# Four heads' scores at a time in two halves of the keys, batches written out, and the routing tables joined to the dense stage

**Profiler page.** The page is one execution under the profiler, slowest core; times in us unless marked ns, Lnnn a source line. Parts: engine busy times, 40 slices in busy tenths (PEclk is TensorE's granted clock), DMA queues, the critical chain, the costliest instruction groups (busy, mean ns, idle before and its releaser), DMA issues. The chain is left out here.

```text
span 2505.3 us, 39432 instructions
## 1 busy us (share of the span) xinstructions
PE 2253.1 (90%) x13564; PEld 1581.1 (63%) x13565; DVE 1216.8 (49%) x2072; ACT 936.2 (37%) x1523; POOL 535.5 (21%) x574
## 2 busy tenths in 40 slices
PE   6899999987893899999848999999869997999995
PEld 4777777765861444444427777777659535777773
DVE  3466666654722222222264666666533014777776
ACT  2355555543110111111112555555433104656663
POOL 0000000001375455445400000000012301232321
PEclk9899999985896899999968999999858998999997
DMA  4300000003000999999630100000030005756652
GB/s 155 133 30 30 30 30 30 1 1 131 1 1 22 334 319 344 317 335 286 155 147 29 37 32 25 25 25 1 1 132 1 34 0 220 279 216 213 244 186 65
DMA packets 64805, 287.89 MB, mean 115 GB/s; under 512 B 11740, under 2 KB 12142, under 8 KB 45354
## 3 DMA queue, kind: packets, MB, share of 16 engines
q1 hardware_dynamic: 42842, 246.40, 26.2%
q0 software_dynamic: 21840, 39.69, 7.4%
HBM read 257.85 MB, written 33.96 MB: 116 GB/s over the span
## 5 line engine op out<-in xcount | busy, mean ns | idle before, releaser
L582 ACT ACTIVATE probs<-ps,stat 100x722 f32<-100x722 f32 x256 | 219.3, 862 | 152.4 <-DVE stat L519 76.0
L1214 PE MATMUL pgu<-ring,xT 128*128 x560 | 267.5, 601 | 6.5 <-issue 2.4
L434 PE MATMUL pt<-ident,probs 100*128 100x100 f32 x1536 | 194.3, 266 | 50.2 <-ACT pTs L570 49.2
L570 ACT ACTIVATE pTs<-pt 128x600 f32<-128x600 f32 x256 | 171.9, 671 | 114.2 <-PE pt L434 108.3
L434 PEld LDWEIGHTS pt<-ident,probs 100*128 100x128 f32 x1536 | 158.5, 149 | 86.2 <-DVE probs L507 45.7
L1214 PEld LDWEIGHTS pgu<-ring,xT 128*128 128x128 f32 x560 | 100.2, 192 | 114.0 <-issue 113.6
L507 DVE TENSOR_SCALAR probs<-probs,stat 100x722 f32<-100x722 f32 x256 | 157.6, 616 | 9.1
L1571 DVE TENSOR_TENSOR ws_low<-w,ws_high 128x2048 fp32r<-128x2048 f32 x63 | 142.9, 2291 | 24.1 <-ACT ws_high L1502 24.1
L1260 ACT ACTIVATE sg<-pgu 128x256 f32<-128x256 f32 x70 | 26.9, 384 | 313.2 <-PE pgu L1214 313.2
L1228 PE MATMUL pd<-ring,hT 128*128 x280 | 132.7, 596 | 1.7 <-issue 0.8
L519 DVE CUSTOM_DVE_ANT_0 ps<-ps,madd 100x722 f32<-100x722 f32 x128 | 114.1, 933 | 36.0 <-PE ps L425 36.0
(11 more groups left out here) (252 smaller groups left out, 5084.5 us busy)
## 6 DMA issues: line engine op xcount, KB each, us to landing
ring<-in_l_ew SPq DMA_DIRECT2D x64, 1536.0 KB, 8.8
w<-in_l_ew SPq DMA_DIRECT2D x64, 1024.0 KB, 8.0
xnT<-in_ctxT SPq DMA_DIRECT2D x14, 1444.0 KB, 7.0
wu<-in_l_up SPq DMA_DIRECT2D x2, 4096.0 KB, 12.6
b<-in_l_eb SPq DMA_DIRECT2D x8, 1024.0 KB, 4.7
moe_sum<-zrow SPq DMA_DIRECT2D x3, 2048.0 KB, 13.4
moe<-moe_sum SPq DMA_DIRECT2D x24, 200.0 KB
wd<-in_l_down SPq DMA_DIRECT2D x2, 2048.0 KB, 11.6
```

The source lines that it names most:

```text
L434: last = pe.transpose(pt[:, kc // 3, (kc % 3) * S:(kc % 3 + 1) * S], probs[s % 4][:, kc * P:(kc + 1) * P], ident[0:S, 0:S])
L570: act.activation(pTs[:, g % 2, s % HPC, :, :].rearrange("k (a c) q -> k a (c q)", a=2), pt[:, :, 0:3 * S], ACT.Copy).then_inc(t_out, 1)
L582: act.activation(probs[s % 4][:, 0:SK], scores_of(s), ACT.Exp, bias=stat[:, s, 1:2], scale=-1.0 if masked else 1.0, accum_out=stat[:, s, 2 ...
L1214: last = pe.matmul(pgu[p][:, :], xT[p][:, c, :], wgu[c], start=c == 0, stop=c == DC - 1)
```

**Starting point.**

| | value |
|---|---|
| median of 3 runs | 2503.39 us (2495.83 to 2504.03) |
| the profiled execution | 2507.09 us, span 2505.3 us, mean granted clock 0.929 |
| TensorE matmul / VectorE / ScalarE / GpSimd busy | 90% / 49% / 37% / 21% |
| masked maximum of 722 columns, VectorE, x128 | 933 ns |
| exponential of 722 columns, ScalarE, x256 | 862 ns |
| normalisation of 722 columns, VectorE, x256 | 616 ns |
| one transposition, TensorE, x1536 | 194.3 us busy in all |
| weight loads for the transpositions | 158.5 us busy in all |

**Computes.**

```python
# attention, 16 heads of 32; layer 0 masked, layer 1 not
q, k, v = split_heads(layernorm(x) @ w_q + b_q), split_heads(ctx @ w_k + b_k), split_heads(ctx @ w_v + b_v)
attn = softmax(where(mask == 0, -1e9, q @ k.T / sqrt(32)))
x = x + tanh(g_xattn[l]) * (merge_heads(attn @ v) @ w_out + b_out)
# feed-forward: a dense part and top-k experts (layer 0: 64 experts, top 8, capacity 256; layer 1: 8, top 2)
h = layernorm(x)
w, idx = top_k(softmax(h @ gate_w), K);  w = w / sum(w)
pos = exclusive_cumsum(one_hot(idx))      # place of each token in its expert's list
x = x + tanh(g_ffn[l]) * (dense(h) + sum_k w[k] * expert[idx[k]](h))
```

**Modification.**

- Scores go by four heads (a group) and half of the keys (362 and 360 columns), one PSUM bank per head. Each half has a maximum, an exponential and a sum of its own; per group, a few small operations turn the two maxima and sums into two factors, by which the halves are normalised.
- The output bias is scaled by the gate and added to x on GpSimd ahead of the attention, so the residual is one operation. Zeroing of rows in DRAM moves there too. Padding keys are no longer transposed; eight probability buffers stand in place of four.
- Pieces, scores and transpositions of the first batch are interleaved, the pieces' order is new, and the eight batches are written out for TensorE, VectorE and ScalarE.
- Place counts use fp32r matmuls over many tokens' columns at once; constants are prepared before the logits; the scatter takes its 8 x K entries straight from the tables with no copies and no waits between; the table is read back and transposed inside `dense_and_route`.

```diff
-SEG = ((0, 512), (512, SK))
+SEG = ((0, 362), (362, SK))
...
-        ps = [cx.enter_context(nc.psum_tensor(env.name(f"ps{n}"), [P, 1024], F32)) for n in range(2)]
+        ps = [cx.enter_context(nc.psum_tensor(env.name(f"ps{n}"), [P, 512], F32)) for n in range(HPC)]
...
+        NHALF = 2 * NG
+        BESIDE = {4: (("k", 0, 0), ("k", 0, 1)), 5: (("k", 1, 0), ("k", 1, 1)), 6: (("k", 2, 0), ("k", 2, 1)),
+                  7: (("v", 0), ("v", 1)), 8: (("k", 3, 0), ("k", 3, 1)), 9: (("v", 2), ("v", 3)),
+                  10: (("v", 4), ("v", 5)), 11: ()}
...
-        def over_batches(engine, body):
-            with engine.Fori(0, B // 2 - 1) as i:
-                for p in range(2):
-                    body(i * 2 + p, p, 2)
-            for p in range(2):
-                body(B - 2 + p, p, 1 - p)
+        def over_batches(body):
+            for b in range(B):
+                body(b, b % 2, min(2, B - 1 - b))
...
+                        pe.wait_ge(exp_done, b * (2 * H) + (g * 2 + seg) * HPC)
+                    k0, k1 = SEG[seg]
+                    for x, y in PARTS:
+                        for j in range(HPC):
+                            rows = slice(j * DH, (j + 1) * DH)
+                            last = pe.matmul(ps[j][0:S, 0:k1 - k0], qb[p][x][rows, g, :], kT[y][rows, g, k0:k1],
+                                             start=(x, y) == PARTS[0], stop=(x, y) == PARTS[-1])
...
+                            dve.tensor_tensor_reduce(out=scores, in0=scores, in1=madd[p][:, k0:k1], scale=-1.0,
+                                                     scalar=3.0e38, op0=ALU.add, op1=ALU.min,
+                                                     accum_out=least_of).then_inc(max_ready, 1)
...
+                        act.activation(probs[g % 2 * HPC + j][:, k0:k1], ps[j][0:S, 0:k1 - k0], ACT.Exp,
+                                       bias=less_max[:, g, seg, j:j + 1], scale=-1.0 if masked else 1.0,
+                                       accum_out=sums[:, g, seg, j:j + 1]).then_inc(exp_done, 1)
...
+                    for h in HALVES:
+                        if h < NHALF or left:
+                            scores(*at_half(b, p, h))
+                        tb, _, tg, late = at_half(b, p, h - 2)
+                        turn = h < NHALF + 2 or left
+                        pieces = BESIDE[h] if left else ()
+                        if h % 2 == 0:
+                            weighted_values(b, p, h // 2 - 2, left)
+                        if pieces:
+                            piece(pieces[0])
+                        if turn:
+                            transposed(tb, tg, 2 * late)
+                        if pieces:
+                            piece(pieces[1])
+                        if h == HALVES[-1]:
+                            outputs(b, left)
+                        if turn:
+                            transposed(tb, tg, 2 * late + 1)
...
-                        for t in range(B):
-                            for j in range(t + 1):
-                                pe.matmul(ppos[:, t * E:(t + 1) * E], (before if j == t else ones)[:, :],
-                                          chosen[:, j, :], start=j == 0, stop=j == t)
+                        pe.matmul(ppos[:, 0:E], before_r[:, :], chosen_r[:, 0, :], start=True, stop=True)
+                        for j in range(B - 1):
+                            pe.matmul(ppos[:, (j + 1) * E:B * E].rearrange("s (t e) -> s t e", e=E), ones_r[:, :],
+                                      chosen_r[:, j:j + 1, :].broadcast_to([S, B - 1 - j, E]), start=j == 0,
+                                      stop=False, skip_group_check=True)
+                        pe.matmul(ppos[:, E:B * E], before_r[:, :],
+                                  chosen_r[:, 1:B, :].rearrange("s t e -> s (t e)"), start=False, stop=True,
+                                  skip_group_check=True)
...
+                for t in range(B):
                     for k in range(K):
                         pool.indirect_dma_start(
-                            out=env.slot_table[:, :], in_=entry_now[p][:, k, :], in_offset=None,
-                            out_offset=bass.IndirectOffsetOnAxis(ap=slot_now[p][:, k:k + 1], axis=0))\
-                            .then_inc(scattered[p], 16)
+                            out=env.slot_table[:, :], in_=entry[:, t, k, :], in_offset=None,
+                            out_offset=bass.IndirectOffsetOnAxis(ap=slot_at[:, t, k:k + 1], axis=0))\
+                            .then_inc(scattered, 16)
```

More of the change, by code:

```diff
@@ L414, in scores @@
                         pe.wait_ge(q_ready, b * 2 + 2)
-                    if i % 2 == 0:
-                        ready = max(PIECES.index(("k", c, 0)), PIECES.index(("k", c, 1)))
-                        pe.wait_ge(piece_out, b * NPIECE + ready + 1)
+                    pe.wait_ge(piece_out, b * NPIECE + (PIECES.index(("k", g, seg)) + 1))
                     if not first:
[L420 to L426, removed]
@@ L492, in _, with outputs, first_piece @@
-                over_batches(pe, body)
+                def outputs(b, more):
+                    pe.wait_ge(ao_ready, b * NG + NG)
+                    if more:
+                        pe.wait_ge(piece_out, b * NPIECE + (NPIECE + PIECES.index(("v", 4)) + 1))
+                    for c in range(DC):
+                        last = pe.matmul(pp[0:S, :], aoT[:, c, :], wo[:, c, :], start=c == 0, stop=c == DC - 1)
+                    last.then_inc(o_mm, 1)
+                def first_piece(*what):
+                    make_piece(pe, what, 0, True)
@@ new lines, in _ @@
+                pe.sem_inc(pv_mm, 2)
+                first_piece("k", 0, 0)
+                first_piece("k", 0, 1)
+                scores(0, 0, 0, 0, True)
+                first_piece("k", 1, 0)
+                first_piece("k", 1, 1)
+                scores(0, 0, 0, 1)
+                first_piece("k", 2, 0)
+                first_piece("k", 2, 1)
+                scores(0, 0, 1, 0)
+                first_piece("v", 0)
+                transposed(0, 0, 0, True)
+                first_piece("v", 1)
@@ L510, in maximum, with maxima @@
-                def maximum(b, p, s):
-                    if masked and s == 0:
+                dve.memset(pt[:, :, :], 0.0).then_inc(pt_clear, 1)
+                dve.sem_inc(res_done, 1)
+                def maxima(b, p, g, seg):
+                    if masked and g == 0 and seg == 0:
                         dve.wait_ge(mask_ready, b + 1)
                         dve.sem_inc(passed, 1)
-                    dve.wait_ge(s_mm, b * NPAIR + s // 2 + 1)
-                    scores = scores_of(s)
+                    dve.wait_ge(s_mm, b * NHALF + (g * 2 + seg + 1))
@@ new lines, in normalised, with first_piece @@
+                def normalised(g, j):
+                    for seg, (k0, k1) in enumerate(SEG):
+                        at = probs[g % 2 * HPC + j][:, k0:k1]
+                        dve.tensor_scalar(at, at, factor[:, g, seg, j:j + 1], None, ALU.mult).then_inc(norm_done, 1)
+                def first_piece(*what):
+                    piece_rest(dve, what, 0, 0)
+                first_piece("k", 0, 0)
+                first_piece("k", 0, 1)
+                maxima(0, 0, 0, 0)
+                first_piece("k", 1, 0)
@@ new lines, in _ @@
+                first_piece("k", 1, 1)
+                maxima(0, 0, 0, 1)
+                segments_apart(0, 0)
+                first_piece("k", 2, 0)
+                first_piece("k", 2, 1)
+                factors(0, 0)
+                maxima(0, 0, 1, 0)
+                normalised(0, 0)
+                normalised(0, 1)
+                first_piece("v", 0)
+                normalised(0, 2)
+                normalised(0, 3)
+                first_piece("v", 1)
+                first_piece("k", 3, 0)
@@ new lines, in _, with residual @@
+                maxima(0, 0, 1, 1)
+                segments_apart(0, 1)
+                first_piece("k", 3, 1)
+                split_low(dve, 1, 0)
+                first_piece("v", 2)
+                factors(0, 1)
+                normalised(1, 0)
+                normalised(1, 1)
+                first_piece("v", 3)
+                split_low(dve, 1, 1)
+                first_piece("v", 4)
+                first_piece("v", 5)
+                split_low(dve, 1, 2)
+                def body(b, p, left):
+                    def residual():
+                        dve.wait_ge(o_mm, b + 1)
+                        xb = x[:, b:b + 1, :] if isinstance(b, int) else x[:, bass.ds(b, 1), :]
+                        xb = xb.rearrange("q a n -> q (a n)")
+                        dve.scalar_tensor_tensor(out=xb, in0=pp[0:S, :], scalar=env.gate[0:S, layer:layer + 1], in1=xb,
+                                                 op0=ALU.mult, op1=ALU.add).then_inc(res_done, 1)
+                    for h in HALVES:
+                        bb, bp, g, seg = at_half(b, p, h)
+                        _, _, tg, late = at_half(b, p, h - 2)
```

(61 more changed lines are left out.)

483 lines of the change are left out of this document (208 added, 275 removed).

**Predicted.** The prediction took TensorE to set the pace of the attention (98.99 of 100 us busy). Attention 75 us, layer 0's routing 32 and layer 1's 10 sum to 117 us saved, so 2386 us, range 2325 to 2445.

**Effect.** New time over old: 0.9621, so faster.

The changed kernel takes **2407.76 us** (median of 4 runs, 2404.13 to 2411.99) against 2503.71 us (2495.83 to 2507.68): a ratio of 0.9621, 95% interval 0.9591 to 0.9652. The profiled execution took 2411.99 us, its span is 2410.2 us (2505.3 before), its mean granted clock 0.946 (0.929 before). The forecast was 2386 us, 2325 to 2445.

The account below looks back on a forecast made before the run.

Parts of the forecast that it names:

- 75 us of attention: Both layers' attention: 30 us a layer over seven overlapped batches, about 8 us a layer from first and last batches.
- 42 us of routing: Expert routing after the attention: 32 us saved in layer 0 and 10 us in layer 1.
- about 4 us in each of fourteen overlapped batches: Attention: TensorE's scores fall from 9.4 to 4.4 us a batch; about 4 of the 5 us saved are kept.
- 8 us a layer in the first and last: Attention: about 8 us a layer from the first batch, pieces and scores interleaved, and the short last batch.
- The price on VectorE: Attention: twice as many maxima and exponentials, some 8 us more a batch; VectorE near 46 of 57 us.
- the road to slower: Attention: VectorE and ScalarE hold back score banks, a batch takes 66 us; routing returns 40; 2527 us; slower 0.04.
- layer 0's routing: Layer 0's routing: earlier scatter start, no copies or waits, and a smaller stage boundary save 32 us.
- an earlier start of the scatter: Layer 0's routing: wide matmuls cut VectorE's 14.29 us wait to about 4, moved constants give 5; 15 us earlier.
- copies and waits gone from it: Layer 0's scatter: two copies and a wait per batch, about 11 us in all, disappear.
- a smaller boundary: Layer 0's routing: the 10 us stage boundary before the table's transposition shrinks by 6 us.
- Layer 1's routing: Layer 1's routing, where dense products hide the scatter: 10 us saved.

**Why the prediction was right in the whole and wrong in the routing.**

The forecast was 2386 us (2325 to 2445) from 75 us of attention and 42 us of routing; 2407.8 us was measured, 22 more. The attention gave 79 us and the routing 19.

**The main cause of the gain: the attention.** With the new routing under the old attention the kernel took 2494.5 us, with both changed 2407.8: 87 us come with the attention, 79 of them inside it by the traces. About 44 of the 79 are TensorE's time for the scores, and most of the rest is a shorter last batch in each layer. The forecast said that TensorE sets the pace of the overlapped batches and that four heads would run side by side in four groups of 32 rows. Both hold. Three passes of a half group take 0.68 us, and with every pass done twice, so that the scores again take 9.4 us of TensorE a batch, layer 0's overlapped batch went from 58.8 back to 61.3 us, what it was before, and the attentions lost 44 of their 79 us. (Layer 1's went from 58.7 to 61.2 us, 0.6 us above what it was before, so 44 is a little too much.)

**How the attention's gain is spread was wrong.** The forecast had about 4 us in each of fourteen overlapped batches and 8 us a layer in the first and last; the traces have 2.6 and 1.9 us a batch and about 25 us a layer. Two terms were mis-sized. The scores of a half group (four heads, half of the keys) were put at 0.55 us by scaling passes over more columns, and take 0.68: from start to start the middle one takes 0.16 us, but the first and the last 0.25 and 0.27. So the batch saves 4.0 us and not 5. And 1.3 us of that comes back as TensorE waiting, mostly for ScalarE's copies of transposed probabilities, now that TensorE is busy 96.8% and not 99.0%. On the other side, the last batch, which has no projections of a next one to hide behind, fell from 61 to 44.3 and 41.7 us. That is not score time, for doubled passes left it at 46.6 and 46.3. There each step is a chain through VectorE, ScalarE and back, and fewer steps are left (four half groups in place of six pairs, by the traces); TensorE's wait there for ScalarE's copies fell from 18.6 to 13.2 us. That the number of steps is the cause is argued from these traces, not tested, and what the granted clock gave there (0.61 before, 0.65 after; 0.57 and 0.72 in layer 1) was not separated. The first batches gained 5.2 and 9.2 us; the doubled passes took back 2.8 and 3.3 of that, and what brought the rest was not taken apart. The two errors, too much in the overlapped batches and too little in the others, happened to cancel: that 79 us came so near to 75 is luck.

**The price on VectorE was near, and the road to slower wasn't taken.** 46 us of VectorE in a batch of 57 were expected; about 43 of 59 were measured. The extra work had been put at 8 us a batch on VectorE and on ScalarE, and by the busy shares came to 4 to 6 and 5. Split maxima, exponentials and factors did not hold back the score banks, and the 66 us batch of the forecast's worst case is 58.8 us.

**Writing out the batches** had no term in the forecast. With the first six batches as a loop again the kernel took 2432.3 us, 24.6 more: each turn leaves TensorE idle for 3.2 us at its branch and lengthens a batch by 4.2 to 4.9 us, 18 us over the four turns. The old order had hidden the same branch behind eight queued matmuls (3.6 us together), so the writing out protects a quarter of the gain rather than making it.

**The step that failed: layer 0's routing, 32 us forecast, 5 measured.** The forecast summed an earlier start of the scatter (15 us), copies and waits gone from it (11 us) and a smaller boundary between its end and the table's transposition (6 us). The first two came, at 13 and 11 us; the boundary grew instead, from 10 to 28 us. The error was to count GpSimd's copies as pure cost and to take for granted the dense part's second matmul, the down product, which runs on TensorE beside the scatter. Without the copies, the signals by which TensorE hands its sums to VectorE arrive up to 43 us late; TensorE stands still for 34 us, the down product takes 97 us instead of 55, and the table's transposition, queued behind it on TensorE, starts at 765 us, 28 us after the scatter's end. With the old scatter put back (copies, waits and loop) the product took 56.8 us and the kernel 2393.8 us (0.957 of the kernel before, where the change as made has 0.962): the stage is 12 us shorter, though its scatter takes 11 us longer. With the copies made into buffers that nobody reads, and no loop, the product took 56.8 us as well; with waits that were met at once and no copies it took 99.8, and with a different wait on SyncE 97.3. So it is GpSimd's interludes of copying between the scatters that keep the signals on time; whether by the copies or by the pause of 0.87 us that each makes was not tried, and why the signals come late stays open. Without the standstill, the transposition would have followed the scatter's end (736.6) by the 4.6 us that it does with the copies, 24 us earlier than it did: an estimate of 29 us for the stage, close to the 32.

**Layer 1's routing** gave 14 us, 10 were forecast; its 16 scatters are over in 20 us and its down product, 110 us, shows no standstill.

**What to carry to other kernels.**

Heads of 32 rows can share TensorE four at a time, and where TensorE is the limit the time saved there is what counts, even if the engines behind it do more and smaller work; but price the part of the stage that has nothing to overlap with by itself, for the last batches gave 36 of the attention's 79 us. Before taking small instructions off an engine because they only cost time, look at what runs beside them: here 11 us fewer on GpSimd stopped TensorE for 34. When an order of work changes inside a loop, see what stands in TensorE's queue ahead of the branch.

**What the runs showed of the hardware that was not expected.**

- An unbroken run of 64 indirect scatters, 1.29 us apart, on GpSimd, with TensorE passing sums to VectorE beside it: the first sum, 23 us into the run, was taken at once, the next three 9 to 43 us after their matmuls had ended, the last of them 7 us after the last scatter's end; with two copies of 0.2 us and a pause of 0.87 us after every eight scatters, VectorE took the sums every 6.9 us. VectorE's own updates to TensorE came at once in both. The mechanism stays open.
- TensorE's backward branch at a loop's turn took 3.3 to 3.8 us in the three kernels with the loop. It cost nothing where eight matmuls, 3.6 us together, stood queued ahead of it, and 4.2 to 4.9 us a turn where only one transposition did.
- Matmuls for different groups of 32 rows overlap though issued one group of two after the other: three passes for two heads followed by three passes for two others took 0.69 us, the same as passes for four heads at a time.
